# A graph attention layer with expert FFN: node projection moved into the softmax stage, 512-word gathered rows, and the experts' up product with stationary weights

## The diff under test

The node stage keeps normalising and turning, stores the turned tiles (xT_d), and forms the logits as a product of a turned tile with eight folded columns (wa = sum over o of Wh * att, worked out once on VectorE). The projection is done in the softmax stage: turned tiles are loaded by GpSimd's queue, TensorE projects, ScalarE copies and stores rows of 512 words, with the Exp calls put ahead of tiles 33 to 36. The sums of the heads' weights are taken from columns of the first one-hot product (137 columns) instead of the ones in the gathered rows. In the experts VectorE copies the chosen expert's up weights and its bias column to a fixed place; the up product then has them stationary and the turned rows moving, so that its result is already turned, and Gelu reads it from PSUM with its bias.

```diff
+CA = 2 * HD + 9
+AW = CA + 2 * HD
+SUM_AT = (HD + 3, HD, HD + 1, HD + 2)
+UPW = KD * FF + FF // P
 # node stage
-   nc.vector.tensor_copy(xp[:, j, :, 0:HD], psX[:, j % 2]...)               # copy_out
-   nc.vector.tensor_reduce(aN[...], prod[:, j % 2]..., AX_X, ALU.add)       # node_logits
-   for s in range(2): nc.gpsimd.tensor_tensor(prod[:, j % 2, s], xp[:, j, :, 0:HD], att[:, s], ALU.mult)
+   def fold(n, j):                                                          # once, at step 2
+       for s in range(2):
+           nc.vector.tensor_tensor(prod[:], wc[:], att[:, s]..., ALU.mult)
+           nc.vector.tensor_reduce(wa[:, :, s * H:(s + 1) * H], prod[:], AX_X, ALU.add)
-   nc.tensor.matmul(psX[:, j % 2], xT[:, j, k * P:(k + 1) * P], wc[:, k]..., ...)
+   nc.tensor.matmul(psA[:, j % 2, 0:2 * H], xT[:, j, k * P:(k + 1) * P], wa[:, k], ...)
+   nc.scalar.copy(aN[...], psA[:, j % 2, 0:2 * H])
-   act.dma_start(xp_d[row, :], xp[:, j]...)
+   act.dma_start(xT_d[bass.ts(n * S + j, P), :], xT[:, j])
 # softmax stage
+   XR, EXP_AT = 5, 33
     @block.gpsimd
         for h in range(H): nc.gpsimd.tensor_tensor(aself[:, h], aself[:, h], adst[:, h], ALU.add)
+        for t in range(NT):
+            if t >= XR: pool.wait_ge(projected, t - XR + 1)
+            pool.dma_start(xT[:, t % XR], xT_d[t * P:(t + 1) * P, :])
+    @block.tensor
+        for t in range(NT):
+            pe.wait_ge(xT_in[t % XR], 16 * (t // XR + 1))
+            if t >= 2: pe.wait_ge(xp_ready, t - 1)
+            for k in range(KD):
+                nc.tensor.matmul(psX[:, t % 2], xT[:, t % XR, k * P:(k + 1) * P], wc[:, k]..., ...)
     @block.scalar
-        for h in range(H): act.wait_ge(logits_ready, 2 * h + 2); ... ACT.Exp of asv, aself
+        for h in range(H): act.dma_start(wc[:, :, h], a["Wh"][h]...)
+        for t in range(NT):
+            if EXP_AT <= t < EXP_AT + H:
+                h = t - EXP_AT
+                act.wait_ge(logits_ready, 2 * h + 2)
+                for part in (asv, aself):
+                    nc.scalar.activation(part[:, h], part[:, h], ACT.Exp)
+            act.wait_ge(projected, t + 1)
+            if t >= XR: act.wait_ge(stored[t % XR], 16 * (t // XR))
+            nc.scalar.copy(xp[:, t % XR], psX[:, t % 2]...)
+            act.wait_ge(xp_ready, t + 1)
+            act.dma_start(xp_d[t * P:(t + 1) * P, :], xp[:, t % XR]...)
 # aggregation
-   g = sb(c, "g", [P, RING, UT, H, HD + 1])
+   g = sb(c, "g", [P, RING, UT, H, HD])
-   nc.vector.tensor_copy(d4[:, w], x10E[:, tiles(n, s), 0:4])
-   nc.vector.tensor_copy(first[:, w, :, HD:], x10E[:, tiles(n, s), 4:10])
+   nc.vector.tensor_copy(first[:, w, :, HD:], x10E[:, tiles(n, s), 1:10])
-   nc.tensor.matmul(psO[:, s % 4, 0, 0:HD + 6], onehot[:, w, k], first[:, w, k], ...)
+   nc.tensor.matmul(psO[:, s % 4, 0, 0:HD + 9], onehot[:, w, k], first[:, w, k], ...)
-   nc.tensor.matmul(psO[:, s % 4, bank, at:at + HD + 1], wh[:, w, k, h - 1], g[...], ...)
+   nc.tensor.matmul(psO[:, s % 4, bank, at:at + HD], wh[:, w, k, h - 1], g[...], ...)
 # experts
+   nc.vector.tensor_copy(wu[:, i % 2], weights_of(w1, i, chosen[i]))        # copy_up
-   for k in range(KD): nc.tensor.matmul(psU[:, i % 2, 0:FF], xT[:, i % 2, k * P:(k + 1) * P], w[:, k], ...)
+   for f in range(FF // P):
+       for k in range(KD):
+           nc.tensor.matmul(psU[:, i % 2, f * P:(f + 1) * P], wu[:, i % 2, k * FF + f * P:k * FF + (f + 1) * P],
+                            xT[:, i % 2, k * P:(k + 1) * P], ...)
-   nc.vector.tensor_tensor(hp[:, i % 2], psU[:, i % 2, 0:FF], weights_of(b1, i, chosen[i]), ALU.add)
-   nc.scalar.activation(hr[:, i % 2], hp[:, i % 2], ACT.Gelu)
-   nc.tensor.transpose(psH[:, i % 2, f * P:(f + 1) * P], hr[:, i % 2, f * P:(f + 1) * P], ident[:])
-   nc.vector.tensor_copy(hT[:, i % 2], psH[:, i % 2, 0:FF])
+   nc.scalar.activation(hT[:, i % 2, f * P:(f + 1) * P], psU[:, i % 2, f * P:(f + 1) * P], ACT.Gelu,
+                        bias=wu[:, i % 2, KD * FF + f:KD * FF + f + 1])
-   eng.dma_start(rec[:, e, B1:B2], a["b1_" + bank][e].partition_broadcast(P))
+   eng.dma_start(rec[:, e, W1:W2], a["b1_" + bank][e].rearrange("(f p) -> p f", p=P))
```

More of the change, by code:

```diff
@@ L37 @@
 ET = NT + NE - 1
[L38 to L42, removed]
+CA = 2 * HD + 9
+AW = CA + 2 * HD
+HEAD_AT = (0, HD + 9, CA, CA + HD)
+SUM_AT = (HD + 3, HD, HD + 1, HD + 2)
+UPW = KD * FF + FF // P
+REC = UPW + FF // P * D + D
 REGION = (NE - 1) * NT + ET
@@ L121, in ps @@
             return stack.enter_context(nc.psum_tensor(name, shape, dt))
-        xp_d = dram("xp_d", [NP, RW])
+        xp_d = dram("xp_d", [NP, D])
         as_d = dram("as_d", [NP, H])
+        xT_d = dram("xT_d", [NP, D])
         src_d = dram("src_d", [NG, GE], I32)
@@ L162, in _, with node_logits @@
                     pool.wait_ge(ci, 2)
-        def project_nodes():
+        def node_logits():
             S = 4
@@ L170, in project_nodes @@
                 att = sb(c, "att", [P, 2, H, HD])
-                prod = sb(c, "prod", [P, 2, 2, H, HD])
+                prod = sb(c, "prod", [P, KD, H, HD])
+                wa = sb(c, "wa", [P, KD, 2 * H])
                 early = x10E[:].rearrange("p t c -> p (t c)")
@@ L262, in normalise @@
                                                     ALU.subtract, ALU.mult).then_inc(xl_ready[j], 1)
[L264 to L273, removed]
+                        def fold(n, j):
+                            if step_of(n, j) == 2:
+                                dve.wait_ge(w_in, 16 * H)
+                                dve.wait_ge(att_in, 32)
+                                for s in range(2):
+                                    if s:
+                                        dve.wait_ge(folded, 2 * s)
+                                    nc.vector.tensor_tensor(prod[:], wc[:], att[:, s].unsqueeze(1).to_broadcast([P, KD, H, HD]), ALU.mult).then_inc(folded, 1)
+                                    dve.wait_ge(folded, 2 * s + 1)
+                                    nc.vector.tensor_reduce(wa[:, :, s * H:(s + 1) * H], prod[:], AX_X, ALU.add).then_inc(folded, 1)
                         def plan(n, j):
@@ L320, in deviation @@
                             nc.gpsimd.tensor_tensor(rstd[:, j], ve[:, j], halfneg[:], ALU.pow).then_inc(rstd_ready[j], 1)
[L322 to L328, removed]
                         def plan(n, j):
@@ L351, in turn, with sum_logits @@
                             last.then_inc(xlT_ready[j], 1)
-                        def project(n, j):
+                        def sum_logits(n, j):
                             if isinstance(n, int) and n * S + j == 0:
-                                pe.wait_ge(w_in, 16 * H)
+                                pe.wait_ge(folded, 4)
                             pe.wait_ge(xT_ready[j], n + 1)
-                            earlier(pe, xp_ready, n, j, 2)
+                            earlier(pe, logits_ready, n, j, 2)
                             for k in range(KD):
[L359 to L362, removed]
+                                last = nc.tensor.matmul(psA[:, j % 2, 0:2 * H], xT[:, j, k * P:(k + 1) * P], wa[:, k], start=(k == 0), stop=(k == KD - 1))
+                            last.then_inc(logits_summed[j], 1)
+                        pipeline(pe, S, NT, [(0, turn), (1, sum_logits)])
                     @block.scalar
@@ L367, in copy_turned, with keep @@
                             act.wait_ge(xlT_ready[j], n + 1)
-                            reused(act, proj_ready[j], n, n)
+                            reused(act, logits_summed[j], n, n)
+                            reused(act, xT_stored[j], n * 16, n)
                             nc.scalar.copy(xT[:, j], psT[:, j % 2]).then_inc(xT_ready[j], 1)
-                        def store(n, j):
[L372 to L379, removed]
+                        def keep(n, j):
+                            act.wait_ge(logits_summed[j], n + 1)
+                            act.sem_inc(passed_act, 1)
+                            nc.scalar.copy(aN[:, bass.ds(n * S + j, 1)].rearrange("p a e -> p (a e)"), psA[:, j % 2, 0:2 * H]).then_inc(logits_ready[j], 1)
+                            act.wait_ge(logits_ready[j], n + 1)
+                            act.dma_start(as_d[bass.ts(n * S + j, P), :], aN[:, bass.ds(n * S + j, 1), 0:H].rearrange("p a e -> p (a e)")).then_inc(stored[j], 16)
+                        def store(n, j):
+                            act.wait_ge(xT_ready[j], n + 1)
+                            act.dma_start(xT_d[bass.ts(n * S + j, P), :], xT[:, j]).then_inc(xT_stored[j], 16)
+                        pipeline(act, S, NT, [(0, copy_turned), (0, store), (1, keep)])
                         for j in range(S):
-                            act.wait_ge(stored[j], ((NT - 1 - j) // S + 1) * 32)
+                            act.wait_ge(xT_stored[j], ((NT - 1 - j) // S + 1) * 16)
+                        for j in range(S):
+                            act.wait_ge(stored[j], ((NT - 1 - j) // S + 1) * 16)
         def unit_rows():
```

(102 more changed lines are left out.)

60 lines of the change are left out of this document (25 added, 35 removed).

## The program it belongs to

```python
xn  = layernorm(x)
xp  = einsum('ni,hio->hno', xn, Wh)                 # 4 heads of 128
e   = (xp*att_src).sum(-1)[:, src] + (xp*att_dst).sum(-1)[:, dst]
e   = where(e > 0, e, 0.2*e)
alpha = segment_softmax(e, dst)                     # per head
h   = segment_sum(alpha * xp[:, src], dst) + bias_h
x   = x + layernorm(h @ W_out.T + b_out)*gamma + beta
z   = layernorm(x)
y   = gelu(z @ Ws1 + bs1) @ Ws2 + bs2
for bank in ('sp', 'fq'):                           # top 1 of 8 experts, capacity-limited
    p = softmax(z @ Wr[bank] + br[bank]);  k = argmax(p)
    y += gate * (gelu(z @ W1[bank][k] + b1[bank][k]) @ W2[bank][k] + b2[bank][k])
return x + y
```

## The kernel as it stood

| | |
|---|---|
| median of 3 runs | 2962.28 us |
| profiled execution | 2960.97 us, span 2959.3 us |
| busy share of the span | PE 80%, PEld 63%, DVE 70%, ACT 42%, POOL 58% |
| transfers | 461.74 MB, 156 GB/s over the span |
| HBM read, written | 394.30 MB, 70.57 MB |

### One profiled run, no edit

The page is one execution under the profiler, slowest core; times in us unless marked ns, Lnnn a source line. Parts: engine busy times, 40 slices in busy tenths (PEclk is TensorE's granted clock), DMA queues, the critical chain, the costliest instruction groups (busy, mean ns, idle before and its releaser), DMA issues. The chain is left out here.

```text
span 2959.3 us, 62840 instructions
## 1 busy us (share of the span) xinstructions
PE 2371.7 (80%) x15524; PEld 1868.2 (63%) x15525; DVE 2066.0 (70%) x5171; ACT 1249.8 (42%) x2890; POOL 1727.2 (58%) x1721
## 2 busy tenths in 40 slices
PE   5994777771078888888888888869999985999998
PEld 2442777770068878878888787835555543666665
DVE  5884666668688888888888888858777763333333
ACT  0111666640135555555555555524444431333333
POOL 4773665641057777777777777712343444666665
PEclk8996999995579999999999999989999997999999
DMA  3553776740057777777777777744545533875775
GB/s 104 129 129 105 207 214 197 212 145 0 1 141 198 200 201 200 201 199 201 203 200 202 202 199 200 200 142 139 135 131 148 136 94 105 218 147 109 124 127 95
DMA packets 297368, 461.74 MB, mean 156 GB/s; under 512 B 142079, under 2 KB 156463, under 8 KB 297250
## 3 DMA queue, kind: packets, MB, share of 16 engines
q0 software_dynamic: 103360, 276.41, 37.9%
q1 hardware_dynamic: 172736, 158.27, 20.7%
q10 hardware_dynamic: 21174, 25.90, 2.5%
HBM read 394.30 MB, written 70.57 MB: 157 GB/s over the span
## 5 line engine op out<-in xcount | busy, mean ns | idle before, releaser
L870 POOL DMA_INDIRECT g<-xp_d,ix x832 | 843.8, 1014 | 255.6 <-issue 207.2
L954 PE MATMUL psO<-g,wh 128*128 x5568 | 722.5, 281 | 0.0
L954 PEld LDWEIGHTS psO<-g,wh 128*128 128x128 f32 x5568 | 685.0, 197 | 0.0
L950 PE MATMUL psO<-first,onehot 128*128 128x134 f32 x1856 | 321.3, 297 | 184.3 <-ACT first L936 171.8
L936 ACT ACTIVATE first<-g,first 128x128 f32 x928 | 320.0, 392 | 331.1 <-SPq L852 327.4
L932 ACT ACTIVATE wh<-onehot,d 128x128 f32<-128x128 f32 x928 | 316.5, 388 | 202.7 <-DVE onehot L899 105.0
L950 PEld LDWEIGHTS psO<-first,onehot 128*128 128x128 f32 x1856 | 256.0, 197 | 223.4 <-ACT first L936 204.2
L608 PE MATMUL psV<-t,loT 128*128 128x196 bf16 x2088 | 262.1, 258 | 90.5 <-DVE acc L580 72.7
L901 DVE TENSOR_TENSOR wh<-onehot,d 128x512 f32<-128x512 f32 x464 | 321.0, 692 | 15.9
L543 POOL DMA_INDIRECT gs<-as_d,ixC x232 | 223.3, 963 | 153.4 <-DMA ixC<-srcE 89.3
L918 DVE TENSOR_TENSOR acc<-acc,psO 128x263 f32 x464 | 196.5, 423 | 135.0 <-PE psO L954 120.1
(11 more groups left out here) (277 smaller groups left out, 3812.5 us busy)
## 6 DMA issues: line engine op xcount, KB each, us to landing
x10E<-dlb_d SPq DMA_DIRECT2D x58, 512.0 KB
lob<-lob_d SPq DMA_DIRECT2D x58, 384.0 KB
hib<-hib_d SPq DMA_DIRECT2D x58, 384.0 KB
g<-xp_d,ix POOLq DMA_INDIRECT x832, 3.8
xp_d<-xp ACTq DMA_DIRECT2D x49, 258.0 KB, 4.6
xpF<-xp_d SPq DMA_DIRECT2D x49, 258.0 KB
xl_d<-xlF ACTq DMA_DIRECT2D x49, 256.0 KB, 5.3
x10E<-in_x SPq DMA_DIRECT2D x48, 256.0 KB, 4.8
```

The lines of the kernel that those rows point to most:

```text
L870: pool.indirect_dma_start(g[:, s, k].rearrange("p h o -> p (h o)"), None, xp_d, bass.IndirectOffsetOnAxis(ap=ix[:, s, k:k + 1], axis=0)).t ...
L950: nc.tensor.matmul(psO[:, s % 4, 0, 0:HD + 6], onehot[:, w, k], first[:, w, k], start=(k == 0), stop=(k == UT - 1))
L954: last = nc.tensor.matmul(psO[:, s % 4, bank, at:at + HD + 1], wh[:, w, k, h - 1], g[:, bass.ds(slot_of, 1), k, h].rearrange("p a o -> p ( ...
```

## Forecast, written ahead of the run

The prediction took TensorE to bound the node stage and experts, and GpSimd's gather issue mostly the aggregation. Its terms, -57 + 62 - 15 - 18 - 3 = -31 us, gave 2,931 us, range 2,885 to 2,985.

## Timing with the edit

Run time went down by 1.8%.

The changed kernel takes 2907.39 us (median of 4 runs, 2902.39 to 2909.45) where the kernel before, run beside it, takes 2960.49 us: ratio 0.9818, 95% interval 0.9801 to 0.9835, some 53 us less. The span of the profiled execution falls from 2959.3 to 2900.7 us.

| stage | before, us | after, us | difference |
|---|---|---|---|
| node stage | 254.7 | 176.0 | -78.7 |
| edges into rows, gather of the logits (lines unchanged) | 421.8 | 415.6 | -6.2 |
| softmax stage | 132.1 | 196.5 | +64.4 |
| rows back into edge columns (lines unchanged) | 24.9 | 24.5 | -0.4 |
| aggregation | 1108.5 | 1092.5 | -16.0 |

The account below looks back on a forecast made before the run.

Parts of the forecast that it names:

- 57 us forecast: Node stage: taking away the 4,096-column projection gains 41 x 1.4 = 57 us; the folding hides in the slow start.
- the forecast pace of 2.45 us a tile: Node stage after the change: transfers allow 2.2 us a tile at best, 2.45 us taken, against 3.85 us before.
- only 41 tiles at that pace: Node stage: some 41 tiles run at 3.85 us before and gain; the first eight are slow for other reasons.
- the forecast named the transfers: Node stage: once the projection leaves TensorE, transfers come next, busy for 0.58 of the time before.
- 62 us forecast: Softmax stage: nearly all of the projection work moved there sticks out past the softmax, a loss of about 62 us.
- The forecast's own figures, 190 us for 130 us: Softmax stage: 130 us before; about 190 us after, with projections starting late behind GpSimd's adds and a trailing store.
- 169 us were forecast: Softmax stage: 49 projections of about 3.45 us each on TensorE, 169 us.
- The forecast's way to slower: Softmax stage: bulk transfers delay small ones and Exp; stage grows 85 us or more, weight loads unhidden: 2,985 us; slower 0.30.
- 15 us forecast: Aggregation: 512-word rows save 29 ns on some of GpSimd's 832 gathers, gain 15 us; VectorE's and TensorE's savings hidden.
- 18 us forecast: Experts: two hidden transposes leave, 0.215 us x 112 tiles = 24 us, 18 kept for the doubled number of weight loads.
- the next stage's faster clock: Stage following the softmax stage: a faster clock gives a few microseconds, 3 us in the sum.

## Looking back

### Why the time fell within the forecast's range, and where its steps missed

The kernel became 1.8% shorter, 53 us by the medians, mainly because the projection left a stage that it bound for one where TensorE was idle, and stuck out of it by less than it had cost. In the two traces the node stage lost 78.7 us and the softmax stage grew by 64.4 us. With the node and softmax stages alone put back, the kernel took 0.9924 of the time before, against 0.9833 for the changed kernel run again: about 27 us. The experts' up product gave about 18 us (0.9895 with it alone undone), and the aggregation's lines about 11 us (0.9963 with them alone changed). The three add up to 56 us, the whole gain within the intervals. The forecast was 31 us less, 2,931 us in a range of 2,885 to 2,985. The 22 us by which it fell short are the size of what it missed in the node stage; its other terms came out within a few microseconds, one of them by luck.

**Node stage: mis-sized, 57 us forecast, 79 measured.** TensorE was the bound before, and the forecast pace of 2.45 us a tile was met: 124 records of 12 a tile in 25 us are 2.42 us. The failing step is that only 41 tiles at that pace were counted, with the start and the end of the stage left as they were. Counted by VectorE's first work on each tile, the 35 tiles from the 13th to the 48th went from 3.89 to 2.33 us each, 54.6 us. The four ahead of them took 20.5 us before and 7.0 us after, another 13.5 us; the granted clock between 50 and 75 us was 0.73 before and 1.00 after, but how much of this the clock makes no run separates. Behind the last tile's arrival the kernel before needed 23.8 us to finish and the changed one 14.8: another 9 us. The last tile followed the one ahead 2.2 us sooner, the first nine came 0.8 us later, and that adds up to the 78.7.

**What bounds the node stage now: the loads of its tiles; the forecast named the transfers.** The trace alone suggests TensorE, which is busy in 25.0 of 25 us. With the logit product's operands swapped, TensorE was busy in 18.0 of 25 us and the stage ended after 174.9 us, against 174.1 unswapped. In both kernels VectorE waited for loads, 20 to 22 of the 75 us from 75 to 150 us, and tiles came at 2.3 us each. TensorE with its 2.42 us fell a little behind and caught up while the last tile was on its way; swapped, it stood 8.61 us for that tile. A stretch in which an engine is always busy doesn't prove that it sets the pace. Why the loads come no faster is open. The forecast took it from the DMA's share, 0.58 before and 0.86 after, but a load took no longer than before from issue to landing: 4.5 us in the median, against 4.8. The stage has four input slots. In the changed kernel's timeline 1.8 us pass from a tile's statistics to the issue of the load for the third tile after it, and 5.2 us on average from that issue to that tile's statistics: 7.0 us for three tiles, 2.33 us each. More slots are thus a rival to lighter transfers, and neither was tried.

**Softmax stage: mechanism right, 62 us forecast, 64 measured** (58.7 between two later runs: 190.2 against 131.5). The forecast's own figures, 190 us for 130 us, differ by 60. The stage holds 14 us of late start, 49 projections that kept TensorE busy for 173 us (3.53 us each; 169 us were forecast), 5 us of standing for the first Exp, and the last stores and the barrier. The forecast's way to slower was there in part: the round trips of small rows beside the bulk transfers took 33.0 and 14.7 us instead of 19.1 and 5.7, and Exp came 23 us later in the stage. That cost some 7 us: the 5 us of standing, and 2.6 us in the 14 tiles behind it, which took 51.2 us against 48.6 in the later run of the same kernel, where TensorE stood 0.7 us and the granted clock did not fall. It cost no more since the projection needed until then anyway: 35 of its tiles were through.

**Aggregation: size right by luck, 15 us forecast, 16 measured; reason wrong.** GpSimd's gathers did get shorter, from 1,014 to 996 ns, but not because of rows of 512 words alone. With rows of 516 words put back they took 997 ns, and with VectorE's dropped copy put back 995 ns. All the aggregation's lines together, changed alone, brought them from 1,013 to 997 ns and the stage from 1,107.2 to 1,093.5 us. Which line does it was not found; rows and copy put back together, the products' widths, and a one-hot product that reads the copied columns again were not tried.

**Experts: right, 18 us forecast, 20 measured.** The transposes' 0.22 us a tile went, the doubled number of weight loads gave 0.06 us back: TensorE's pieces of a tile add up to 3.94 instead of 4.10 us, and with that stage alone put back it passed a tile in 4.1 us again.

**The rest.** A few microseconds were forecast for the next stage's faster clock. In that stage, rows into columns, the granted clock was 0.50 (1.2 GHz) in both traces, though TensorE had projected until 4.1 us ahead of it, and the stage went from 24.9 to 24.5 us: this term missed. The forecast had no term for the stage between the node and softmax stages, whose lines are the same in all kernels. It took 417.1 to 424.5 us in the four traces with the projection in the node stage and 409.4 to 415.6 us in the six with it moved. The two ranges do not overlap, so the 6 us by which the first two traces differ may be the move's as well; what shortens the stage was not found.

### What to carry to other kernels

Moving work under a stage where its engine is idle pays what the old stage loses less what sticks out of the new one; when the work is longer than the stage (here 173 us of projections in 132 us of softmax), both have to be sized, and the start and the tail of the old stage count as well as its pace. When a stage's busiest engine is at 100%, look also at what would be next: here the loads stood right beside it, and lightening the engine by a quarter gave nothing. A shorter instruction beside a changed size is no proof that the size did it: put that one thing back alone.

### What the runs showed of the hardware

The stationary and moving sides of a float32 product could be exchanged almost for free: 16 records of 128 columns took 1.79 us where 8 of 256 columns took 1.73, so a weight load of 128 columns nearly hid behind a record of 112 ns. Behind a record of 8 columns it did not hide: eight such records took 1.71 us in the changed node stage, 214 ns each.

Gathers that took over 1.05 us (the usual one takes 0.95) coincided with one operation. Between 900 and 1800 us all 98 long gathers of the changed kernel and all 159 of the kernel before overlap VectorE's product of one-hot and weights (693 ns, both inputs in SBUF), against about 80% of the short ones. The Trainium skill, "SBUF — State Buffer", section "Who interferes with whom", states that a VectorE operation with two inputs in SBUF contends with a GpSimd instruction that reads SBUF. The overlap agrees with that, but no run here took that product away, so it is not shown to be the cause. With VectorE's small copy put back, 157 gathers were long, all of them beside that product, and the mean of all 832 stayed at 995 ns; so their number is not what shortened the gathers.
